# Products of the identity with itself ahead of eight early items of the matmul engine

## The edit

Ahead of eight items of TensorE's order, the kernel issues a number of matmuls of the 128x128 float32 identity with itself into the unused bank `y_ps`. They come ahead of the item's own waits. Nothing reads their result. All else is as it was.

```diff
+IDLE_PRODUCTS = {("wVP", 0, 1): 3, ("aLN", 1): 3, ("aTR", 0): 2, ("aK", 1): 5, ("aS", 4): 5, ("aLN", 2): 1,
+                 ("wQT", 0, 0): 4, ("aLN", 3): 14}
...
                 pe.wait_ge(ident_loaded, 16)
                 for item in PE:
                     kind = item[0]
+                    for _ in range(IDLE_PRODUCTS.get(item, 0)):
+                        nc.tensor.matmul(y_ps[:, 0:P], ident[:], ident[:], start=True, stop=True)
                     if kind in RING:
```

## The computation

```python
xn = _layernorm(x)
x = x + L0_attn(xn, Wq, Wk, Wv) + L0_ffn(xn, ...)   # causal attention; two-layer local-attention transformer
xn = _layernorm(x)
x = x + L1_attn(xn, ...) + L1_ffn(xn, ...)          # eight query heads with one shared K and V; gated FFN

def L0_ffn(x):                    # B, N = 2, 1024: eight heads of 64, windows of 64
    for l in range(2):
        q, k, v = heads(shift_token(x) @ wqkv[l])
        q, k = rotary_xpos(l2norm(q) * qs[l], l2norm(k) * ks[l])
        x = x + local_attention(q, k, v) @ wo[l]
        a, g = split(layernorm(shift_token(x)) * lg + lb @ w1[l] + b1[l])
        x = x + (a * gelu(g)) @ w2[l] + b2[l]
    return x
```

## Baseline

| what | before |
|---|---|
| time, median of 3 (lowest to highest) | 722.13 us (722.02 to 722.89) |
| the profiled execution's own time | 723.11 us |
| its span in the profile | 721.1 us |
| mean granted TensorE clock | 0.982 of full |
| busy: TensorE (PE), VectorE (DVE), ScalarE (ACT), GpSimd (POOL) | 676.5, 581.3, 533.3, 499.5 us |
| TensorE in the chain that ended last | 64% of the span |

### Its profile

How to read it: one execution, slowest core, us unless ns; L and a number is a source line. 1 busy time by engine, 2 the same in 40 slices (tenths; PEclk the granted TensorE clock), 3 DMA queues, 4 the chain that set the end, 5 groups by cost and what they waited for, 6 DMA issues and landing times.

```text
span 721.1 us, 15524 instructions
## 1 busy us (share of the span) xinstructions
PE 676.5 (94%) x5458; PEld 547.5 (76%) x5458; DVE 581.3 (81%) x1297; ACT 533.3 (74%) x1482; POOL 499.5 (69%) x618
## 2 busy tenths in 40 slices
PE   5677999999898999989999999999999999999996
PEld 3456878687676777757788887888888888888884
DVE  5987889788787888879797788899687878878763
ACT  5656897988988889896987676676766667667662
POOL 4997888999989989998868374464454454543451
PEclk9788999999999999999999999999999999999999
DMA  7300010000100000210100000000000000000000
GB/s 216 111 24 1 3 44 2 25 23 24 34 24 1 25 23 24 70 42 3 44 1 2 23 1 1 1 1 16 1 0 1 16 1 1 0 1 16 1 0 15
DMA packets 14988, 15.59 MB, mean 22 GB/s; under 512 B 1728, under 2 KB 12736, under 8 KB 14912
## 3 DMA queue, kind: packets, MB, share of 16 engines
q1 hardware_dynamic: 14912, 14.61, 7.2%
HBM read 7.26 MB, written 1.05 MB: 12 GB/s over the span
## 4 chain that ended last, share of the span: by engine, by line
PE 64%; DVE 6%; ACT 4%; POOL 4%; issue 2%; DVEq 0%; ACTq 0%; POOLq 0%
PE bank L219 15%; PE bank L220 14%; PE bank L221 14%; PE bank L1152 8%; PE bank L1298 3%; PE bank L1272 2%; PE bank L1281 2%; PE y_ps L219 1%; PE bank L1250 1%; PE y_ps L221 1%; PE y_ps L220 1%; ACT weights L712 1%; DVE rot_b L1010 1%; POOL weights L596 1%; DVE sumsq L992 1%
## 5 line engine op out<-in xcount | busy, mean ns | idle before, releaser
L602 POOL TENSOR_TENSOR weights<-weights,inv 128x512 f32<-128x512 f32 (+3 forms) x144 | 143.7, 1006 | 116.1 <-DVE inv L934 115.8
L705 ACT ACTIVATE weights<-bank,negmax 128x512 f32<-128x512 f32 (+3 forms) x144 | 98.4, 683 | 27.0 <-DVE negmax L927 8.1
L927 DVE TENSOR_REDUCE negmax<-bank 128x1 f32<-128x512 f32 (+3 forms) x144 | 94.9, 660 | 15.9 <-PE bank L221 12.5
L944 DVE TENSOR_TENSOR WL<-bank,WH 128x512 fp32r<-128x512 f32 (+3 forms) x144 | 94.0, 656 | 11.8 <-ACT WH L737 7.4
L712 ACT ACTIVATE weights<-bank,wnegmax 128x128 f32<-128x128 f32 x256 | 91.9, 389 | 12.8 <-DVE wnegmax L1017 3.1
L737 ACT CAST WH<-bank 128x512 fp32r<-128x512 f32 (+3 forms) x144 | 82.0, 577 | 23.5 <-PE bank L1152 23.3
L564 POOL TENSOR_TENSOR rot<-rot,rot_b 128x512 f32<-128x512 f32 x64 | 82.8, 1293 | 12.8 <-DVE rot_b L1010 12.6
L1152 PE MATMUL bank<-ident,weights 128*128 128x128 f32 x552 | 84.2, 273 | 1.5 <-DVE rot_b L1010 1.1
L1152 PEld LDWEIGHTS bank<-ident,weights 128*128 128x128 f32 x552 | 67.7, 140 | 18.4 <-DVE rot_b L1010 1.4
L596 POOL TENSOR_TENSOR weights<-weights,winv 128x512 f32<-128x512 f32 x64 | 67.4, 1055 | 6.6 <-DVE winv L1025 6.6
L620 POOL TENSOR_TENSOR HL<-gl,HH 128x512 fp32r<-128x512 f32 (+1 forms) x36 | 46.8, 1300 | 33.4 <-DVE gl L979 33.2
(11 more groups left out here) (187 smaller groups left out, 1975.6 us busy)
## 6 DMA issues: line engine op xcount, KB each, us to landing
V<-V SPq DMA_DIRECT2D x32, 192.0 KB, 2.9
V<-l_w_all_in SPq DMA_DIRECT2D x6, 259.5 KB, 3.1
gl<-l_w_all_in SPq DMA_DIRECT2D x6, 259.5 KB, 3.1
x_tok<-l_x_in SPq DMA_DIRECT2D x4, 256.0 KB, 5.9
out_dram<-x_tok SPq DMA_DIRECT2D x4, 256.0 KB, 2.3
KT<-l_rotary_in SPq DMA_DIRECT2D x1, 512.0 KB, 4.2
tables<-l_w_all_in SPq DMA_DIRECT2D x1, 512.0 KB, 3.5
tables<-l_w_all_in SPq DMA_DIRECT2D x1, 448.0 KB, 3.3
```

What stands on the lines that cost most here:

```text
L602: nc.gpsimd.tensor_tensor(w, w, inv[:, T % 8:T % 8 + 1].to_broadcast([P, n]), ALU.mult)\
L705: nc.scalar.activation(weights[:, k, 0:n], ps[:, 0:n], ACT.Exp, bias=negmax[:, T % 8:T % 8 + 1], accum_out=rowsum[:, T % 8:T % 8 + 1]).the ...
L927: nc.vector.tensor_reduce(negmax[:, T % 8:T % 8 + 1], bank[:, ring.bank(item), 0:n], AX_X, ALU.max, negate=True).then_inc(max_ready, 1)
L944: nc.vector.tensor_tensor(low, ps[:, 0:n * P].rearrange("p (k q) -> p k q", q=P), f32(high), ALU.subtract).then_inc(dve_used, 1)
```

## Expected

TensorE's low-clock work at 40 to 45 and 60 to 65 us was taken as what the others wait for. Gains of 2.5, 1.3 and 0.2 us gave 722.1 - 4.0 = 718.1 us, range 715.8 to 720.8.

## On the chip

The edit hardly moved the run time (-0.25%).

| what | before | changed |
|---|---|---|
| time, median of 12 runs (lowest to highest) | 722.23 us (721.52 to 723.33) | 720.64 us (720.07 to 721.19) |
| ratio to before, 95% interval | | 0.9975 (0.9966 to 0.9984) |
| the profiled execution: time, span | 723.11, 721.1 us | 720.67, 718.7 us |
| mean granted TensorE clock | 0.982 | 0.996 |

The kernel became 1.6 us faster, where 4.0 us were forecast.

What follows compares the result with a forecast made beforehand.

Steps and rivals of the forecast that it cites:

- The step: In TensorE's waits before 65 us, added products keep the clock near full; fourteen take at most 3.7 of 4.67 us.
- The failed step: Work from 57.72 to 63.30 us: about half the time at full clock, nearly all on the path; counted 2.5 us.
- The term for the work at 41 to 46 us: TensorE's work from 41.62 to 46.43 us could give 2.4 us; counted 1.3, as VectorE had only 1.55 us idle.
- The 0.2 us counted for the stretches before 40 us: Earlier low-clock stretches of TensorE, counted together as a gain of 0.2 us.
- The lead was carried to the end: After 65 us the clock is full anyway and the order fixed, so the 4.0 us should last to the end.
- The way to the slower side: Clock falls anyway, fourteen products take up to 7.3 us, 2.6 over the wait: about 724.7 us; slower given 0.08.
- The price of products at the low clock: Four float32 products of 128x128 on TensorE take 2.08 us at the low clock, 1.06 us at the full one.

## Looking back

### Why the kernel became 1.6 us faster and not 4.0

Two things lie between 1.6 us and 4.0. A chain of work on GpSimd let only 1.3 of the 2.5 us through that TensorE saved behind aLN 3, the transpose of the fourth normalised sequence; and the one execution that the forecast was worked out from was 0.9 us slower than the kernel's median.

**The clock was forecast rightly where the forecast counted on it.** The step: products in the waits keep TensorE's clock near full, and fit into the waits. After the change the granted clock was 0.92 from 40 to 45 us (0.50 before) and 1.00 from 60 to 65 us (0.64 before), which is nearly throughout the higher of its two levels, 2.4 GHz. From 36 to 40 us it was lower than before, 0.68 against 0.93. The fourteen products ahead of aLN 3 took 3.29 us, inside a wait that had been 4.67 us. The Trainium skill says that TensorE's slow clock is its default and that activity releases it ("TensorE: Matmul & The Clock Gate", section "What's actually happening"); the traces agree behind that wait, where the clock was 0.50 over the 5.58 us of work when TensorE had idled and 1.00 when products had filled it.

**The failed step: that the time saved behind aLN 3 is nearly all on the path.** The forecast counted 2.5 us for the work behind aLN 3, because VectorE was idle there for 3.3 us of five. (That idle time is of 60 to 65 us; from 57.72 to 63.30 us, where the work lay, it was 1.7 us.) TensorE did save 5.58 - 3.05 = 2.5 us, and VectorE did get its next scores 64.93 - 61.01 = 3.9 us earlier, 2.7 us more than aLN 3 itself. But another item of TensorE soon after, the transpose of rotated queries and keys, needs a result of GpSimd, and GpSimd's chain (two Newton steps of the norms and the scaling, behind VectorE's sums of squares) does not pass through the work that became faster. In the kernel before TensorE came 0.98 us after that result was ready; in the changed kernel it waits 1.55 us for it. From aLN 3 to the first product of weights and values the kernel before took 16.37 us and the changed one 15.06: 1.3 us came through, and not 2.5. Of these, 0.96 us had come through at the hand-over, and 0.35 us are a wait for ScalarE, 4 us later, that the changed kernel does not have.

**The cause is shown, not only argued.** With six small GpSimd operations of that chain left out (one Newton step, about 2 us), the changed kernel took 719.17 us instead of 720.64, and the wait was gone: from aLN 3 to the first product of weights and values it then took 13.69 us, 2.7 less than the 16.37 of the kernel before. The same step left out of the kernel without the products gave 721.77 us, the same as before's 722.30 within the interval. So GpSimd's chain was hidden behind TensorE's slow clock and became the limit once the clock was high. The Trainium skill ("Perfetto Trace Analysis", section "Optimization Strategies") advises, where the matmul engine waits for others, to optimise the engines that block the critical path; here that is worth 1.5 us in the changed kernel and nothing measurable before it.

**The term for the work at 41 to 46 us was of the right size for that execution, in part by luck.** 1.3 us were counted, since VectorE was idle for 1.55 us there; aLN 3 started 57.72 - 56.47 = 1.25 us earlier. That idle time was not what was won: from 40 to 45 us VectorE was idle for 2.04 us after the change. What moved were two results that VectorE waits for. It started on the sums of squares behind TensorE's projections at 43.74 instead of 44.73 us, and on the split of transposed weights at 47.36 instead of 48.70 us. The 0.2 us counted for the stretches before 40 us did not come through: VectorE was 0.59 us ahead at 38 us, but the transpose at 41.62 us waits for GpSimd and started at 41.67.

**The forecast took one execution for the kernel.** 1.25 and 1.31 us make 2.56 us, and the two spans differ by 2.4 us; the medians differ by 1.6. The profiled execution of before took 723.11 us, its median is 722.23. Two more profiles of the same kernel started aLN 3 at 57.28 and 57.12 us instead of 57.72, and took 5.37 and 5.08 us behind it instead of 5.58, since the clock rose at another point of the same work. Against these two the change gives 73.29 - 71.53 = 1.8 and 72.85 - 71.53 = 1.3 us at the product of weights and values. The Trainium skill ("TensorE: Matmul & The Clock Gate", section "What's actually happening") says that the point of transition varies from run to run; the traces agree, as the granted clock from 60 to 65 us was 0.64, 0.77 and 0.85 in the three.

**The products do not add up.** Only the fourteen ahead of aLN 3 gave 0.8 us, all the others 1.4 us, all together 1.6 us. With the others alone TensorE already waited 0.36 us for GpSimd, though its work behind aLN 3 took 1.3 us longer than with the fourteen. So once the others are there, the fourteen are worth 0.3 us by the medians (720.91 and 720.64), and the intervals do not tell the two kernels apart.

**The lead was carried to the end, as forecast:** 2.56 us at 74 us, 2.4 us at the end, with a clock that was full in both.

**The way to the slower side, products that run at the low clock and past their wait, cost nothing that shows.** One product did run so: ahead of aLN 2, the third sequence's transpose, at 38.58 us. VectorE's tile for aLN 2 was ready at 38.53 us, but the transpose started at 39.11, and ScalarE took its result at 40.21 us, 0.21 later than before. VectorE waited longer for TensorE's projections right after, so nothing of it shows behind that. The price of products at the low clock, 2.08 us for four, was read at 9.9 us, where the profile grants 1.00. That the clock was low there rests on durations alone: products of 128x512 took 0.63 us from 12 to 15 us, as at 0.50 from 33 to 36 us, and 0.39 to 0.40 us soon after 16 us.

### What to carry to other kernels

Work put into a wait to hold TensorE's clock paid here little more than up to the next hand-over from another engine. So find, in the kernel before, when that engine's result was ready and when TensorE came for it: that slack (here 0.98 us, against 2.5 us saved) was close to what came through at the hand-over, 0.96 us, and the idle time of a third engine did not tell. A later wait that vanished gave another 0.35 us. And where the clock changes inside the stretch, one profile is one draw: compare its own time with the median before its durations go into a sum.

### What the runs showed of the hardware

The same instructions behind the same wait took 5.58, 5.37, 5.08, 4.62 and 4.37 us in five executions without the fourteen products, since the clock rose at different points of them (0.64, 0.77, 0.85, 0.92 and 0.97 granted from 60 to 65 us), and 3.05 to 3.06 us in three executions with them. Between the lowest and the highest time of the whole kernel lay 1.1 us in 12 runs with all products and 1.8 us in 12 runs before; 27 more runs of before spread over 1.5 us. That the products make the time steadier is not shown.

The granted clock of the profile does not show every slow stretch: over the first 20 us it is 1.00 in the kernel before, and yet matmuls of 128x512 took 0.63 us there until 15 us, as long as at 0.50.
